# Chunk 0 of a selective scan: half of the convolution and the step sizes' sums on VectorE, tiles scanned one by one

## What was changed

For chunk 0 alone:
- TensorE and ScalarE no longer make the convolution of tiles 2 and 3. VectorE makes them, with one tensor_scalar and three scalar_tensor_tensor each, straight into `xc`, behind its last inner product; the statistics of chunks 1 to 7 come behind that. The two tiles leave the bank rotation; who waited for all of the convolution waits for a new semaphore `s_cv` as well.
- VectorE instead of GpSimd makes the sum and the product of each step-size tile.
- ScalarE issues the decays of steps 0 to 3 behind the Ln of the tiles (0 behind tile 1, 1 behind tile 2, 2 and 3 behind tile 3), GpSimd the inputs of steps 0 to 3 where it had the products, and VectorE scans step m - 1 behind the product of tile m. The early ones ahead of pass 0 are gone.
- Chunk 1 is normalised by VectorE, behind the first step product, instead of by ScalarE at k = 55.
- The transposes of chunk 0 wait for each row tile of the normalised input, not for all four.

```
+FIRST = (2, 3)
+def by_hand(name, c):
+    return c == 0 and name in [f"cv{d}" for d in FIRST]
...
+    def convs_emptied(e, c):
+        all_emptied(e, [name for name in CONVS if not by_hand(name, c)], c)
+        e.wait_ge(s_cv, TAPS * len(FIRST))
...
-                e.wait_ge(s_xn, J * (c + 1))
                 room(e, b, c)
                 for j in range(J):
+                    e.wait_ge(s_xn, J * c + (J if c else j + 1))
...
-                if k == PROJ[b] + THIRD[q]:
+                if k == PROJ[b] + THIRD[q] and not by_hand(b, c):
...
-            if k == ACT_AT["norm_x"][j]:
+            if k == ACT_AT["norm_x"][j] and c != 1:
...
+                if c == 0 and m:
+                    act_decay(e, 0, m - 1)
+                if c == 0 and m == ND - 1:
+                    act_decay(e, 0, m)
...
+    def dve_norm_x(e):
+        e.wait_ge(s_p0n, 2)
+        e.wait_ge(s_x, 32)
+        all_filled(e, ["xnT0", "xnT1"], 0)
+        for j in range(J):
+            i = e.tensor_scalar(xn[:, j, :], xp[:, j, :], r0[:, J + j:J + j + 1], nmr[:, J + j:J + j + 1], ALU.mult, ALU.add)
+        i.then_inc(s_xn, J)
+
+    def dve_convs(e):
+        for d in FIRST:
+            emptied(e, f"inner{d}", 0)
+        for q in range(TAPS):
+            for i, d in enumerate(FIRST):
+                to, tap = xc[0][:, d, :], w_cv[:, d, q:q + 1]
+                if q == 0:
+                    e.tensor_scalar(to, xin[:, d, 0:CH], tap, None, ALU.mult).then_inc(s_cv, 1)
+                else:
+                    e.wait_ge(s_cv, len(FIRST) * (q - 1) + i + 1)
+                    e.scalar_tensor_tensor(out=to, in0=xin[:, d, q:q + CH], scalar=tap, in1=to, op0=ALU.mult, op1=ALU.add).then_inc(s_cv, 1)
...
+    def step_sum(e, c, m):
+        par = c % 2
+        e.wait_ge(s_ln, ND * c + m + 1)
+        e.tensor_tensor(dt[par][:, m, :], dt[par][:, m, :], u[par][:, m, :], ALU.add).then_inc(s_dt, 1)
+
+    def step_input(e, c, m):
+        par = c % 2
+        e.wait_ge(s_dt, ND * c + m + 1)
...
+        e.tensor_tensor(u[par][:, m, :], dt[par][:, m, :], xc[par][:, m, :], ALU.mult).then_inc(s_u, 1)
...
-            if k == POOL_AT["dt"][m]:
-                e.wait_ge(s_ln, ND * c + m + 1)
-                e.tensor_tensor(dt[par][:, m, :], dt[par][:, m, :], u[par][:, m, :], ALU.add).then_inc(s_dt, 1)
+            if k == POOL_AT["dt"][m] and c:
+                step_sum(e, c, m)
             if k == POOL_AT["dt"][m] + 1:
...
+                if c:
+                    step_input(e, c, m)
+                else:
+                    pool_input(e, 0, m)
...
-                if 0 <= loop < NCH:
+                if 0 <= loop < NCH and (loop, k) not in [(0, d) for d in range(ND - 1)]:
                     dve_scan(e, loop, k)
...
-                if (loop, k) == (-1, 26):
+                if (loop, k) == (-1, max(DVE_AT["inner"])):
+                    dve_convs(e)
                     dve_stats_x(e, 1)
+                for m in range(ND):
+                    if (loop, k) == (-1, POOL_AT["dt"][m]):
+                        step_sum(e, 0, m)
+                        step_input(e, 0, m)
+                        if m == 0:
+                            dve_norm_x(e)
+                        else:
+                            dve_scan(e, 0, m - 1)
```

More of the change, by code:

```diff
@@ L83, in bank_table @@
             for names, c, now in ((POST, loop - 2, SLOTS + k), (PROJ, loop + 1, k), (POST, loop - 1, k), (LEAD, loop + 2, k)):
-                turn += [(name, c) for name in names if 0 <= c < NCH and slot(names, name, c) == now]
+                turn += [(name, c) for name in names if 0 <= c < NCH and slot(names, name, c) == now and not by_hand(name, c)]
     return {use: (i % NQ, i // NQ + 1) for i, use in enumerate(turn)}
@@ L273, in program @@
     s_w = sem("s_w"); s_w2 = sem("s_w2"); s_c = sem("s_c"); s_id = sem("s_id"); s_cst = sem("s_cst"); s_an = sem("s_an")
-    s_x = sem("s_x"); s_xs = sem("s_xs"); s_p0v = sem("s_p0v"); s_p0r = sem("s_p0r"); s_p0n = sem("s_p0n"); s_xn = sem("s_xn")
+    s_x = sem("s_x"); s_cv = sem("s_cv"); s_xs = sem("s_xs"); s_p0v = sem("s_p0v"); s_p0r = sem("s_p0r"); s_p0n = sem("s_p0n"); s_xn = sem("s_xn")
     s_ln = sem("s_ln"); s_sil = sem("s_sil"); s_ssil = sem("s_ssil"); s_dt = sem("s_dt"); s_u = sem("s_u")
@@ L342, in program, with convs_filled @@
     GATES, INNERS, CONVS = ([f"{name}{d}" for d in range(ND)] for name in ("gate", "inner", "cv"))
+    def convs_filled(e, c):
+        all_filled(e, [name for name in CONVS if not by_hand(name, c)], c)
+        e.wait_ge(s_cv, TAPS * len(FIRST))
+    def convs_emptied(e, c):
+        all_emptied(e, [name for name in CONVS if not by_hand(name, c)], c)
+        e.wait_ge(s_cv, TAPS * len(FIRST))
     def sh(c):
@@ L489, in pe_proj @@
                     room(e, "bT", c)
-                    all_emptied(e, CONVS, c)
+                    convs_emptied(e, c)
                 i = e.matmul(at("bT", c)[0:2 * NS, :], w_bc[:, q, :], xcs[:, q, :], start=(q == 0), stop=(q == ND - 1))
@@ L657, in act_proj @@
         for d in range(ND):
-            if k == ACT_AT["conv"][d]:
+            if k == ACT_AT["conv"][d] and not by_hand(f"cv{d}", c):
                 filled(e, f"cv{d}", c)
@@ L753, in act_main @@
         if k + AHEAD_ACT < SLOTS:
-            act_decay(e, c, k + AHEAD_ACT)
+            if c or k + AHEAD_ACT >= ND:
+                act_decay(e, c, k + AHEAD_ACT)
         elif c + 1 < NCH:
@@ L941, in pool_norm_x @@
         newton(e, s_p0r, s_nx, s_p0n, g, mv[:, r], va[:, r], r0[:, r], tn[:, r], nmr[:, r])
+    def step_sum(e, c, m):
[5 more added lines that the diff above has]
+        e.wait_ge(s_dt, ND * c + m + 1)
+        if by_hand(f"cv{m}", c):
+            e.wait_ge(s_cv, TAPS * len(FIRST))
+        else:
+            emptied(e, f"cv{m}", c)
+        e.tensor_tensor(u[par][:, m, :], dt[par][:, m, :], xc[par][:, m, :], ALU.mult).then_inc(s_u, 1)
     def pool_proj(e, k, c):
@@ L946, in pool_proj @@
             if c:
-                all_filled(e, CONVS, c - 1)
+                convs_filled(e, c - 1)
             if c % 2:
@@ L952, in pool_proj @@
         for m in range(ND):
-            if k == POOL_AT["dt"][m]:
-                e.wait_ge(s_ln, ND * c + m + 1)
-                e.tensor_tensor(dt[par][:, m, :], dt[par][:, m, :], u[par][:, m, :], ALU.add).then_inc(s_dt, 1)
+            if k == POOL_AT["dt"][m] and c:
+                step_sum(e, c, m)
             if k == POOL_AT["dt"][m] + 1:
-                e.wait_ge(s_dt, ND * c + m + 1)
-                emptied(e, f"cv{m}", c)
-                e.tensor_tensor(u[par][:, m, :], dt[par][:, m, :], xc[par][:, m, :], ALU.mult).then_inc(s_u, 1)
+                if c:
+                    step_input(e, c, m)
+                else:
+                    pool_input(e, 0, m)
         if k == POOL_AT["skip"]:
-            emptied(e, f"cv{ND - 1}", c)
+            convs_emptied(e, c)
             if c:
@@ L1037, in pool_main @@
         if k + AHEAD_POOL < SLOTS:
-            pool_input(e, c, k + AHEAD_POOL)
+            if c or k + AHEAD_POOL >= ND:
+                pool_input(e, c, k + AHEAD_POOL)
         elif c + 1 < NCH:
@@ L1104, in pool_scan @@
         for loop in range(-2, NCH + 2):
[L1105 to L1108, removed]
             for k in range(SLOTS):
@@ L1134, in act_scan @@
                 e.wait_ge(s_an, 2)
-            if loop == 0:
-                for k in range(AHEAD_ACT):
-                    act_decay(e, 0, k)
             for k in range(SLOTS):
```

## The program it belongs to

```
x_inner = x_inner * silu(gate)                       # both from xn @ in_proj_w
xc = causal depthwise conv of x_inner, 4 taps, 512 channels
dt = softplus(xc @ dt_w + dt_b)
Bm, Cm = xc @ B_w, xc @ C_w
h = exp(dt * A) * h + dt * Bm * xc                   # per channel and state, over time
y = sum over states of h * Cm + D_skip * xc
```

## The kernel as it stood

| | us |
|---|---|
| median of 3 runs | 1683.79 (1683.27 to 1689.22) |
| profiled execution | 1688.78 |
| its span in the profile | 1687.1 |
| TensorE, VectorE busy | 1494.5, 1353.8 |
| ScalarE, GpSimd busy | 996.3, 1038.9 |
| first scan of VectorE starts | 70.68 |

### Profiler output for the unedited kernel

The page is one execution under the profiler, slowest core; times in us unless marked ns, Lnnn a source line. Parts: engine busy times, 40 slices in busy tenths (PEclk is TensorE's granted clock), DMA queues, the critical chain, the costliest instruction groups (busy, mean ns, idle before and its releaser), DMA issues.

```text
span 1687.1 us, 23869 instructions
## 1 busy us (share of the span) xinstructions
PE 1494.5 (89%) x6642; PEld 993.3 (59%) x6642; DVE 1353.8 (80%) x2425; ACT 996.3 (59%) x1964; POOL 1038.9 (62%) x1191
## 2 busy tenths in 40 slices
PE   7888899998999998999998778599999999999990
PEld 3354655655645655645655556366777777777760
DVE  4399999899999999999999996266576676766765
ACT  3567668659658668668577564244454454545544
POOL 0679779879879889889799885312222322223224
PEclk9899899999999999999999869799999999999995
DMA  6111122211221121211113643415222222222226
GB/s 203 39 50 39 51 57 67 83 57 40 89 57 51 70 64 49 84 46 56 64 51 104 200 138 121 144 41 135 33 36 36 36 36 38 37 36 36 36 30 205
DMA packets 88031, 119.90 MB, mean 71 GB/s; under 512 B 11169, under 2 KB 62209, under 8 KB 87905
## 3 DMA queue, kind: packets, MB, share of 16 engines
q1 hardware_dynamic: 66976, 86.61, 16.6%
q0 software_dynamic: 16704, 27.57, 8.3%
q10 hardware_dynamic: 4224, 4.19, 0.7%
HBM read 84.72 MB, written 33.10 MB: 70 GB/s over the span
## 4 chain that ended last, share of the span: by engine, by line
PE 33%; POOL 6%; DVE 5%; issue 5%; ACT 2%; DMA 2%; SPq 0%; POOLq 0%; DVEq 0%; ACTq 0%
PE A L1274 10%; PE bA L1243 10%; PE bH L1243 10%; POOL arena L1034 3%; DVE arena L877 2%; DVE arena_t L894 1%; PE A L1265 1%; DMA sum_scratch<-arena_t 1%; POOL expert_in_scratch L1022 1%; DMA arena_t<-expert_in_scratch 0%; PE bH L602 0%; PE A L532 0%; DVE arena L894 0%; ACT bA L750 0%; POOL rr L138 0%
## 5 line engine op out<-in xcount | busy, mean ns | idle before, releaser
L1034 POOL TENSOR_TENSOR arena<-arena 128x512 f32<-128x512 f32 x512 | 644.2, 1275 | 98.6 <-DVE arena L877 96.7
L750 ACT ACTIVATE bA<-arena,a_neg 128x512 f32<-128x512 f32 x512 | 351.7, 691 | 235.7 <-DVE arena L877 225.4
L602 PEld LDWEIGHTS bH<-ident,arena 128*128 128x128 f32 x2048 | 250.9, 147 | 300.4 <-DVE arena L877 129.8
L602 PE MATMUL bH<-ident,arena 128*128 128x128 f32 x2048 | 327.9, 287 | 83.2 <-DVE arena L877 65.6
L877 DVE TENSOR_TENSOR_SCAN arena<-bA,arena 128x512 f32<-128x512 f32 x256 | 305.8, 1211 | 50.0 <-ACT bA L750 33.2
L877 DVE TENSOR_TENSOR_SCAN arena<-bA,hl,arena 128x512 f32<-128x512 f32 x256 | 321.6, 1271 | 2.5 <-ACT bA L750 2.1
L1307 ACT COPY hT<-arena_t 32x160 f32<-32x160 f32 x568 | 182.5, 321 | 76.7 <-DVE arena_t L1291 70.9
L1297 DVE STREAM_TRANSPOSE hT<-arena_t 32x192 f32<-32x192 f32 x568 | 205.9, 363 | 6.6
L1401 POOL DMA_INDIRECT sum_scratch<-arena_t x71 | 113.6, 1599 | 147.6 <-issue 118.5
L1395 POOL DMA_DIRECT2D arena_t<-expert_in_scratch x71 | 40.8, 575 | 257.4 <-issue 257.4
L1274 PE MATMUL A<-arena,hT 128*128 x852 | 197.2, 381 | 2.1 <-DVE hT L1297 2.1
(11 more groups left out here) (191 smaller groups left out, 1999.2 us busy)
## 6 DMA issues: line engine op xcount, KB each, us to landing
arena<-b_scratch SPq DMA_DIRECT2D x128, 256.0 KB, 3.2
arena_t<-expert_in_scratch POOLq DMA_DIRECT2D x71, 132.0 KB, 2.4
arena<-in_L_ffn_Wg_dram SPq DMA_DIRECT2D x8, 704.0 KB
arena<-in_L_ffn_Wu_dram SPq DMA_DIRECT2D x8, 704.0 KB
arena<-in_L_ffn_Wd_dram SPq DMA_DIRECT2D x8, 640.0 KB
arena_x<-in_L_attn_x_dram SPq DMA_DIRECT2D x9, 512.0 KB, 5.0
arena<-in_L_attn_x_dram SPq DMA_DIRECT2D x8, 512.0 KB, 5.2
x_scratch<-arena_x SPq DMA_DIRECT2D x8, 512.0 KB, 3.1
```

What stands on the lines that cost most here:

```text
L602: i = e.transpose(bH[g % NH][:, q * P:(q + 1) * P], hh[:, (n - 1) % 2, q, d * P:(d + 1) * P], ident[:])
L750: e.activation(bA[g % NA][:], dt[c % 2][:, d, :], ACT.Exp, scale=a_neg[:, d, n:n + 1]).then_inc(s_a, 1)
L1034: e.tensor_tensor(bb[:, k % NB, :], u[c % 2][:, d, :], br[:, n % NR, :], ALU.mult).then_inc(s_bb, 1)
```

## A guess before measuring

VectorE was taken to pace the steady part, so chunk 0's lead-in counted: dt3 ending at 62.2 plus a 5.3 us tail put the gates at 67.5 against 70.15. 1683.8 - 2.7 = 1681.1 us, range 1675.5 to 1685.5.

## Timing with the edit

New time over old: 0.9966, so close to no change.

| | before | changed |
|---|---|---|
| median of 11 runs, us | 1685.81 (1683.17 to 1689.89) | 1680.12 (1678.02 to 1684.38) |
| ratio | | 0.9966 (0.9955 to 0.9978) |
| profiled execution, us | 1688.78 | 1679.83 |
| first scan starts | 70.68 | 59.26 |
| sixth scan starts | 76.86 | 72.98 |

A forecast was written before the change was run, and what follows sets the result against it.

The forecast's parts named there:

- (A): Rival: TensorE's clock holds in the gap between dt0 and dt1; -5.0 us, 1678.8 us, chance 0.14.
- Half of the convolution: Chunk 0: TensorE loses 16 of 32 records, 7.0 us; VectorE takes 4.8 us for them, bounds 4.2 and 5.3.
- The queue: ScalarE's Ln and Exp hold bT's copy until 48.1; dt1 starts at 48.75, leaving 2.9 of TensorE's 7.0 us.
- (E): Rival: statistics don't hold up bT, all 7.0 us of TensorE and 2.0 of tail count; -9.0 or more, 1674.8, chance 0.05.
- Transposes of chunk 0: Transposes wait for each row tile, so three of eight move ahead; -0.5 us, bounds -0.35 and -0.7.
- The clock in the pause: The 3.95 us gap between dt0 and dt1 lowers TensorE's clock, costing 2.3 us; dt3 ends at 62.2.
- (B): Rival: the clock holds in both gaps, the second ahead of the gates; -7.4 us, 1676.4 us, chance 0.08.
- (D): Rival: the first gap leaves TensorE at 1.2 GHz through dt1 to dt3, taking 22.3 us; +6.2, 1690.0 us, chance 0.06.
- The tail: From dt3's end to chunk 0's gates: 5.3 us instead of 7.34, gates starting at 67.5 against 70.15.
- The gates at half clock: Chunk 0's gate matmuls run at half clock as before, so the sixth scan moves by the same -2.7 us.
- Passing it on: Behind the sixth scan VectorE is the bound and passes the -2.7 us shift on to the time.
- (C): Rival: the shift isn't passed on, as what comes early may wait in chunk 0's own pauses; 0, 1683.8 us, chance 0.15.

The follow-up runs named there:

- run 1: Changed kernel with ScalarE's Ln and Exp for the statistics of chunks 1 to 7 moved behind the first step-size tile's Ln; ratio 0.9943, -9.6 us against before.
- run 2: Kernel before with only tiles 2 and 3 of chunk 0's convolution moved to VectorE, ahead of the statistics; ratio 0.9998, -0.3 us against before.
- run 4: Changed kernel with only tile 3 of chunk 0's convolution on VectorE; ratio 0.9960, -6.7 us against before.
- run 3: Changed kernel with all four tiles of chunk 0's convolution on TensorE again; ratio 0.9986, -2.4 us against before.
- run 7: As run 1, with ScalarE's two copies of chunk 1 ahead of the decays of steps 2 and 3; ratio 0.9932, -11.5 us against before.
- run 8: As run 7, with three unused matmuls behind chunk 1's transposes; ratio 0.9937, -10.6 us against before.

## Review

### Why the prediction came out as it did

The time, 1680.1 against 1681.1 forecast, is nearer than the gain: -5.7 against -2.7, and the interval of the gain ends at -3.7. Before was 2 us slower over eleven runs than the three runs had shown, which hid part of the difference; that is luck. The gain lies outside the forecast's own -4.5 to -1, and by its size alone (A), with -5.0, would be nearer; the profile rules (A) out. The shift that the steps add up to is that of the sixth scan: -2.7 forecast, 3.9, 3.8 and 3.1 us earlier in three pairs of profiles. What the time holds beyond that arises behind the sixth scan, and no run shows that it belongs to the change. Step by step:

- **Half of the convolution.** 4.8 us on VectorE forecast, 32.09 to 36.95 = 4.86 measured; the six scalar_tensor_tensor took 0.66 from one to the next.
- **The queue.** That bT's copy stays where it was and most of TensorE's 7 us are lost was the main step, and it held: copy at 48.83 (forecast 48.1), pause of 3.65 us (3.95), dt1 at 49.44 (48.75). Runs 1, 2 and 4 show it from three sides. Rival (E) would have needed what run 1 does.
- **Transposes of chunk 0.** -0.5 was taken. In this profile the gates did start 0.66 earlier (13.54 for 14.20), but the clock came up later (19.3 for 18.1) and their group ended 0.3 **later** (23.50 for 23.24). This is where the 0.7 us of the step above come from. In another profile of the changed kernel the gates' group ended at 22.46. The term belongs to the clock more than to the change.
- **The clock in the pause.** It fell, as taken; it cost 1.6 and not 2.3 (3.1 in another profile): 12.69 us with the pause, 11.13 with the pause filled. Rivals (A) and (B) fall, (D) too: 12.69 us is far from 22.3. The shorter pause of 1.32 us ahead of bT left the clock at 1.00. The Trainium skill, "TensorE: Matmul & The Clock Gate", Part 1, has it that the engine's default is the throttled rate and that activity releases it. This trace agrees: with matmuls running the clock was at 0.50 from 50.05 to 53.40 and back at 1.00 behind that. dt3 ended at 62.13 (62.2).
- **The tail.** 5.3 forecast, 62.13 to 67.35 = 5.2 measured. Gates at 67.35 (67.5).
- **The gates at half clock: mis-sized.** The step said that the sixth scan moves by the same as the gates, -2.7, as the gates would run at half clock throughout as before. They ran at 0.70, 8 records in 5.24 us instead of 6.64, and the sixth scan came 5.63 us behind their start instead of 6.71: 1.1 us more. The forecast had this only in its range. Before, the clock was down from 65.9 to 76.1 us, over nearly the whole group; now it fell at 67.1, just ahead of the gates, and was back at 70.5. From the gates to the sixth scan it was 5.50 to 5.75 us in the three profiles of the changed kernel and 6.70 or 6.71 in those of before, but 6.55 in run 3, which has the changed kernel's order there. So how much of the 1.1 us is the change's own stays open.
- **Passing it on: incomplete.** (C) feared that the early start would be lost; the opposite is seen, up to 2 us more at the last scan in two pairs of three. In those two, before had the longer spells at half clock in chunks 0 and 1 behind the gates, 17.1 us against 13.7; in the third pair it is 17.1 against 20.5. I had no term for that. Behind the last scan, the changed kernel's three profiles are another 2 to 5 us shorter, in the experts, where nothing was changed and where the other runs differ by as much among themselves; that is not explained here.
- **Sizes that were off without effect.** Chunk 1's normalisation on VectorE took 2.32 us, not 1.1; it lies in idle time. The first product waited 3.04 us for its row of B, as forecast, and nobody on the path waited for it.

### What to carry to other kernels

Before work is taken off an engine, look at what stands in the **other** queues ahead of the first instruction that would use the gain: here 0.46 us of ScalarE, waiting for VectorE, stood in front of a copy that needed neither. Work moved to a second engine delays everything that this engine had queued, and the consumer of that may sit in a third queue; move the consumer back with it. And price a new pause of TensorE twice: for the wait (3.65 us here) and for the clock behind it (1.6 to 3.1).

### What the runs showed of the hardware

A VectorE tensor_scalar of 128x256 with two per-partition scalars took 0.642 us, longer than one of 128x512 with one scalar in the same kernel (0.486). A sum of two SBUF tensors on VectorE, 0.69 us elsewhere, took 0.85 where GpSimd's product was running when it started (run 7, GpSimd's product from 55.16 to 56.43). In the same run a product that started at 48.39 took 1.41, twice its 0.69, behind a GpSimd product from 47.67 to 49.25 (runs 1 and 8 repeat both lengths). The first sum of the two rows ran alone:

```profile
53.68 0.68 DVE L985 TENSOR_TENSOR arena<-arena 128x512 f32<-128x512 f32 x1
...
56.13 0.85 DVE L985 TENSOR_TENSOR arena<-arena 128x512 f32<-128x512 f32 x1
```

0.30 us of the 0.85 and 0.86 us of the 1.41 lie before the end of GpSimd's product, and 0.55 are left in both. The Trainium skill, "SBUF — State Buffer", Who interferes with whom, has it that such an instruction and a GpSimd one that reads SBUF exclude each other and the later one waits for the whole of the earlier; both lengths fit that, with 0.16 and 0.72 us lost. In the changed kernel the step sums came behind GpSimd's products and took 0.69 us; there it cost nothing.
